# Moving the router of three mixture-of-experts layers out of its own block and into the feed-forward block

### What is the reference?

```python
def _L3_ffn_ref(x, Wg, W1, W2, W3):
    TOP_K = 2
    E = Wg.shape[0]
    scores = jnp.einsum('btd,ed->bte', x, Wg)
    topk_s, topk_i = jax.lax.top_k(scores, TOP_K)
    probs = jax.nn.softmax(topk_s, axis=-1)
    onehot = (topk_i[..., None] == jnp.arange(E)).astype(x.dtype)
    w = jnp.einsum('btk,btke->bte', probs, onehot)
    y = jnp.zeros_like(x)
    for e in range(E):
        h = jax.nn.silu(jnp.einsum('btd,hd->bth', x, W1[e])) * jnp.einsum('btd,hd->bth', x, W2[e])
        y = y + w[..., e:e + 1] * jnp.einsum('bth,dh->btd', h, W3[e])
    return y
```

### What does the change do?

The router's block is gone. Its tensors are a class made beside the feed-forward's, its loads are issued in the layer norm as before, and its work is spread over the feed-forward's block:

- TensorE: the logits come first, then gate and up of n = 0 and gate of n = 1; then the wait for the choice, the turning of the gates, a wait until they are copied, the spread of n = 0, and up and spread of n = 1.
- VectorE: the choice runs after the low parts of the first weights and the source, ahead of the first tile.
- ScalarE: the exponential follows the high parts; the copy of the gates follows the first SiLU.

```diff
-def router(k, name, experts, kind, top, loads_after):
+class Router:
...
+    def logits(self, pe):
+        k, E, s = self.k, self.E, self.s
+        pe.wait_ge(s["loaded"], 32)
+        for b in range(B):
+            for c in range(DC):
+                ins = pe.matmul(k.banks[0:S, 0, b * E:(b + 1) * E], k.xnT[:, c, b * S:(b + 1) * S], self.wr[:, c, :],
+                                start=c == 0, stop=c == DC - 1)
+        ins.then_inc(s["scored"], 1)
+
+    def turn(self, pe):
+        k, E, s = self.k, self.E, self.s
+        pe.wait_ge(s["split"], 1)
+        for b in range(B):
+            ins = pe.transpose(k.banks[0:2 * E, 1 + b // 4, (b % 4) * S:(b % 4 + 1) * S], self.parts[:, b, :],
+                               k.ident[0:S, 0:S])
+        ins.then_inc(s["turned"], 1)
+        pe.wait_ge(s["gates"], 1)
+
+    def exponentials(self, act):
+        s = self.s
+        if self.kind != "choice":
+            act.wait_ge(s["less"], 1)
+            act.activation(self.ex[:, :, :], self.ex[:, :, :], ACT.Exp).then_inc(s["exped"], 1)
+
+    def keep_gates(self, act):
+        k, E, s = self.k, self.E, self.s
+        act.wait_ge(s["turned"], 1)
+        act.copy(k.gates[0:2 * E, :].rearrange("e (g t) -> e g t", g=2), k.banks[0:2 * E, 1:3, 0:NT]).then_inc(s["gates"], 1)
...
-def feed_forward(f, src):
+def feed_forward(f, src, router=None):
...
             if experts:
                 pe.wait_ge(s["extra"], 16)
+                router.logits(pe)
...
-            rise(0, 0, 0, True)
-            rise(0, 0, 1, True)
+            risen_gate(0, 0, 0, True)
+            up_alone(0, 0, 0, True)
+            risen_gate(0, 0, 1, True)
+            if experts:
+                router.turn(pe)
+            spread(0, 0, 0, True)
+            risen_up(0, 0, 1, True)
             over_tiles(pe, tiles, tile)
...
                                    scale=f.sc_g[:, m:m + 1] if scales else OUT_SCALE).then_inc(s["silu"], 1)
+                    if experts and first and n == 0:
+                        router.keep_gates(act)
                     if not last and n == 0:
                         high_gu(*following, not first)
...
             high_dn(0, 0, False)
+            if experts:
+                router.exponentials(act)
...
             if scales:
                 dve.wait_ge(s["scaled"], 3)
+            if experts:
+                router.choose(dve)
             over_tiles(dve, tiles, tile)
...
-                router(k, name, experts, kind, top, f.first_loads)
-                feed_forward(f, k.xnT)
+                chooser = Router(k, inner, name, experts, kind, top)
+
+                def loads(sp):
+                    chooser.loads(sp)
+                    f.first_loads(sp)
+                layer_norm(k, loads)
+                feed_forward(f, k.xnT, router=chooser)
+                k.clear("router")
```

More of the change, by code:

```diff
@@ L1447, in cross_attention, with __init__, loads, choose @@
     k.clear("cross")
-def router(k, name, experts, kind, top, loads_after):
-    nc, a, E = k.nc, k.a, experts
-    with ExitStack() as ctx:
+class Router:
+    def __init__(self, k, ctx, name, experts, kind, top):
         def sb(nm, shape, dt=F32):
[L1459 to L1469, removed]
+            return ctx.enter_context(k.nc.sbuf_tensor(f"{name}_{nm}", shape, dt))
+        self.k, self.name, self.E, self.kind, self.top = k, name, experts, kind, top
+        E = experts
+        self.wr = sb("wr", [P, DC, E])
+        self.lower = sb("lower", [S, E, E])
+        self.score, self.ex = sb("score", [S, B, E]), sb("ex", [S, B, E])
+        self.gt, self.eq = sb("gt", [S, B, E, E]), sb("eq", [S, B, E, E])
+        self.rank, self.gate = sb("rank", [S, B, E]), sb("gate", [S, B, E])
+        self.best, self.total = sb("best", [S, B]), sb("total", [S, B])
+        self.high = sb("high", [S, B, E], F16)
+        self.parts = sb("parts", [S, B, 2 * E])
+        self.s = k.sems("router", ("loaded", "scored", "step", "less", "exped", "split", "turned", "gates"))
+    def loads(self, sp):
+        a, s = self.k.a, self.s
+        sp.dma_start(self.wr[:, :, :], a[f"{self.name}_wr"]).then_inc(s["loaded"], 16)
+        sp.dma_start(self.lower[:, :, :], a[f"lower{self.E}"]).then_inc(s["loaded"], 16)
+    def logits(self, pe):
[23 more added lines that the diff above has]
+        act.copy(k.gates[0:2 * E, :].rearrange("e (g t) -> e g t", g=2), k.banks[0:2 * E, 1:3, 0:NT]).then_inc(s["gates"], 1)
+    def choose(self, dve):
+        k, E, s, kind = self.k, self.E, self.s, self.kind
+        score, ex, gt, eq, rank, gate = self.score, self.ex, self.gt, self.eq, self.rank, self.gate
+        best, total, lower, high, parts = self.best, self.total, self.lower, self.high, self.parts
+        steps = Steps(dve, s["step"])
@@ L1471, in over_last @@
         def over_last(v):
             return v[:, :].unsqueeze(2).broadcast_to((S, B, E))
[L1474 to L1541, removed]
@@ L1542, in router, with ranks @@
-    k.clear("router")
+        def ranks(v):
+            own, others = v.unsqueeze(3).broadcast_to((S, B, E, E)), v.unsqueeze(2).broadcast_to((S, B, E, E))
+            steps.link(dve.tensor_tensor(gt[:, :, :, :], others, own, ALU.is_gt))
+            steps.link(dve.tensor_tensor(eq[:, :, :, :], others, own, ALU.is_equal))
+            steps.link(dve.tensor_tensor(eq[:, :, :, :], eq[:, :, :, :],
+                                         lower[:, :, :].unsqueeze(1).broadcast_to((S, B, E, E)), ALU.mult))
+            steps.link(dve.tensor_tensor(gt[:, :, :, :], gt[:, :, :, :], eq[:, :, :, :], ALU.add))
+            steps.link(dve.tensor_reduce(rank[:, :, :], gt[:, :, :, :], X, ALU.add))
+            steps.link(dve.tensor_scalar(rank[:, :, :], rank[:, :, :], float(self.top), None, ALU.is_lt))
@@ new lines, in choose @@
+        dve.wait_ge(s["loaded"], 32)
+        dve.wait_ge(s["scored"], 1)
+        steps.link(dve.tensor_copy(score[:, :, :].rearrange("s b e -> s (b e)"), k.banks[0:S, 0, 0:B * E]))
+        if kind != "choice":
+            steps.link(dve.tensor_reduce(best[:, :], score[:, :, :], X, ALU.max))
+            dve.tensor_tensor(ex[:, :, :], score[:, :, :], over_last(best), ALU.subtract).then_inc(s["less"], 1)
+            dve.wait_ge(s["exped"], 1)
+        if kind == "softmax_first":
+            steps.link(dve.tensor_reduce(total[:, :], ex[:, :, :], X, ALU.add))
+            steps.link(dve.reciprocal(total[:, :], total[:, :]))
+            steps.link(dve.tensor_tensor(score[:, :, :], ex[:, :, :], over_last(total), ALU.mult))
@@ new lines, in choose @@
+        ranks(score[:, :, :])
+        if kind == "choice":
+            steps.link(dve.tensor_copy(gate[:, :, :], rank[:, :, :]))
+        elif kind == "softmax_first":
+            steps.link(dve.tensor_tensor(gate[:, :, :], score[:, :, :], rank[:, :, :], ALU.mult))
+        else:
+            steps.link(dve.tensor_tensor(ex[:, :, :], ex[:, :, :], rank[:, :, :], ALU.mult))
+            steps.link(dve.tensor_reduce(total[:, :], ex[:, :, :], X, ALU.add))
+            steps.link(dve.reciprocal(total[:, :], total[:, :]))
+            steps.link(dve.tensor_tensor(gate[:, :, :], ex[:, :, :], over_last(total), ALU.mult))
@@ L1545, in over_tiles @@
+        steps.link(dve.tensor_copy(high[:, :, :], gate[:, :, :]))
+        dve.tensor_copy(parts[:, :, 0:E], high[:, :, :])
+        dve.tensor_tensor(parts[:, :, E:2 * E], gate[:, :, :], high[:, :, :], ALU.subtract).then_inc(s["split"], 1)
 def over_tiles(eng, tiles, tile):
@@ L1634, in rise, with risen_gate @@
             def rise(i, j, n, begin):
+                risen_gate(i, j, n, begin)
+                risen_up(i, j, n, begin)
+            def risen_gate(i, j, n, begin):
                 t = 2 * (2 * i + j) + n
@@ L1644, in rise, with up_alone, spread @@
                         [((j, c * P), (c, n * NT)) for c in range(DC)], True, True).then_inc(s["gate"], 1)
+            def up_alone(i, j, n, begin):
                 if not begin or n:
-                    pe.wait_ge(s["prod"], t)
+                    pe.wait_ge(s["prod"], 2 * (2 * i + j) + n)
                 product(5, f.gu_h, f.gu_l, f.src_h, f.src_l,
                         [((j, D + c * P), (c, n * NT)) for c in range(DC)], True, True).then_inc(s["up"], 1)
+            def spread(i, j, n, begin):
                 if experts:
                     if not begin or n:
-                        pe.wait_ge(s["hid"], t)
+                        pe.wait_ge(s["hid"], 2 * (2 * i + j) + n)
                     pe.matmul(k.banks[:, 6, 0:NT], f.expert_of[:, bass.ds((2 * i + j) * P, P)],
@@ L1654, in rise, with risen_up @@
                       .then_inc(s["spread"], 1)
+            def risen_up(i, j, n, begin):
+                up_alone(i, j, n, begin)
+                spread(i, j, n, begin)
             def fall(i, j, n, first, last):
```

### Where does the old version spend its time?

The page is one execution under the profiler, slowest core; times in us unless marked ns, Lnnn a source line. Parts: engine busy times, 40 slices in busy tenths (PEclk is TensorE's granted clock), DMA queues, the critical chain, the costliest instruction groups (busy, mean ns, idle before and its releaser), DMA issues. The chain is left out here.

```text
span 2699.6 us, 43627 instructions
## 1 busy us (share of the span) xinstructions
PE 2322.4 (86%) x15622; PEld 1231.7 (46%) x15622; DVE 1824.3 (68%) x2539; ACT 1154.9 (43%) x2422; POOL 1232.7 (46%) x695
## 2 busy tenths in 40 slices
PE   2688899996999889799999598889799999772778
PEld 2354344444555456344445354446344445341444
DVE  5665777764666767777774666657777775458665
ACT  2346445453444433255455244433245455333443
POOL 4350578783000445278788000654268788124410
PEclk9978899997999879799999699979799999885879
DMA  3012000001221011000000122011000000101011
GB/s 70 16 37 74 1 2 1 1 1 40 62 60 41 20 44 62 7 1 2 1 2 1 46 63 58 10 59 61 9 1 1 1 1 1 46 23 25 14 36 47
DMA packets 70410, 71.03 MB, mean 26 GB/s; under 512 B 34134, under 2 KB 51634, under 8 KB 69782
## 3 DMA queue, kind: packets, MB, share of 16 engines
q1 hardware_dynamic: 70238, 68.73, 8.9%
HBM read 65.86 MB, written 2.69 MB: 25 GB/s over the span
## 5 line engine op out<-in xcount | busy, mean ns | idle before, releaser
L1324 ACT ACTIVATE L_xattn_pr<-banks 128x400 f32<-128x400 f32 x1056 | 475.2, 501 | 551.6 <-PE banks L1236 542.0
L1353 DVE TENSOR_REDUCE L_xattn_top<-banks 128x4 f32<-128x1928 f32 x210 | 443.1, 2110 | 200.5 <-PE banks L1195 200.5
L1183 POOL TENSOR_TENSOR L_xattn_total_w<-L_xattn_total_w,L_xattn_pr 128x800 f32<-128x800 f32 x288 | 542.7, 1884 | 59.1 <-ACT L_xattn_pr L1324 38.4
L1248 PE MATMUL banks<-L_xattn_pr,kv_tok 128*64 128x400 f32 x2112 | 445.5, 501 | 0.4
L1236 PE MATMUL banks<-L_xattn_q_hh,kv_hl 128*64 128x400 f16 x2112 | 362.8, 340 | 2.8 <-ACT L_xattn_pr L1324 2.8
L1236 PE MATMUL banks<-L_xattn_q_l,kv_h 128*64 128x400 f16 x2112 | 357.6, 335 | 0.0
L414 POOL MEMSET L_attn_v<- 100x4096 f32 x3 | 10.5, 3514 | 482.0 <-POOLq L120 482.0
L1236 PEld LDWEIGHTS banks<-L_xattn_q_hh,kv_hl 128*64 128x64 f16 x2112 | 117.4, 108 | 237.9 <-ACT L_xattn_pr L1324 145.2
L1630 PE MATMUL banks<-L_ffn_src_h,L_ffn_gu_h 128*128 128x400 f16 x584 | 197.5, 338 | 14.5 <-DVE L_ffn_src_l L1779 14.4
L1630 PE MATMUL banks<-L_ffn_src_l,L_ffn_gu_h 128*128 128x400 f16 x584 | 197.2, 338 | 0.0
L1630 PE MATMUL banks<-L_ffn_src_h,L_ffn_gu_l 128*128 128x400 f16 x584 | 197.1, 337 | 0.0
(11 more groups left out here) (277 smaller groups left out, 4492.2 us busy)
## 6 DMA issues: line engine op xcount, KB each, us to landing
L_ffn_gu<-in_L_ffn_gu SPq DMA_DIRECT2D x73, 256.0 KB, 2.6
L_xattn_raw<-in_L_xattn_raw SPq DMA_DIRECT2D x32, 384.0 KB, 2.9
L_ffn_dn<-in_L_ffn_dn SPq DMA_DIRECT2D x65, 128.0 KB, 2.0
L_xattn_raw<-in_L_xattn_raw SPq DMA_DIRECT2D x16, 288.0 KB, 2.7
L_xattn_rkr<-in_L_xattn_rkr SPq DMA_DIRECT2D x48, 64.0 KB, 3.0
ctx_raw<-in_ctx SPq DMA_DIRECT2D x8, 352.0 KB
L_xattn_kct<-in_L_xattn_kct SPq DMA_DIRECT2D x16, 96.0 KB, 2.7
L_attn_wo<-in_L_attn_wo SPq DMA_DIRECT2D x4, 256.0 KB, 4.2
```

The costliest lines, as they stand in the source:

```text
L1183: pool.tensor_tensor(to, to, weights_of(LT * v + t), ALU.add).then_inc(sums, 1)
L1248: ins = pe.matmul(k.banks[DL * c:DL * (c + 1), PV, 0:NT], values, weights[:, c * NT:(c + 1) * NT], start=t == 0, stop=t == LT - 1)
L1324: act.activation(weights_of(u)[0:m, c * NT:(c + 1) * NT], k.banks[0:m, c, 0:NT], ACT.Exp)\
L1353: dve.tensor_reduce(top3[:, 4 * p:4 * p + n], k.banks[:, TOPS:TOPS + n, 0:TOP], X, ALU.max)\
```

### How long did it take before?

| what | value |
|---|---|
| median of three runs | 2699.3 us |
| profiled execution, its own time | 2701.35 us |
| its span | 2699.6 us |
| TensorE busy (PE) | 2322.4 us, 86% |
| VectorE busy (DVE) | 1824.3 us, 68% |
| ScalarE busy (ACT) | 1154.9 us, 43% |
| mean granted TensorE clock | 0.909 of full |

### Did it help?

The kernel now needs 0.92% less time.

The changed kernel takes 2673.4 us (median of 4 runs, 2670.2 to 2676.4) against 2698.4 us for the kernel before on the same chip (4 runs, 2697.1 to 2705.8): ratio 0.9908, 95% interval 0.9887 to 0.9929. That is 25.0 us less, with 19 to 30 us in the interval.

A forecast was written before the change was run, and what follows sets the result against it. The prediction saw one serial chain from layer norm to the feed-forward's full pace, with TensorE idle during the choice. Gross 22.6 us less 6 us coming back left 16 to 17 us net: 2682 us, range 2675 to 2689.

The forecast's parts named there:

- give-back: Part of the gross gain lost again behind the second up product, by half-clock restart and later pipeline filling: 6 us in all.
- The choice itself stays on the chain, and nothing is taken off it.: Router's choice on VectorE: the change takes nothing off it, only moves two other things off the serial chain.
- The 18 matmuls (first gate, first up, second gate product) fit beside the choice.: TensorE during the choice: 17 matmuls fill 5.40 us at half clock, fitting the 6.60 us choice, more easily layer 1's.
- The gross gain of 22.6 us: From the choice's end to the second up product, three layers: 8.2 + 7.2 + 7.2 us saved.
- 2.9 us left: After the choice, before the second up product: gates' turning and copy 2.40 us, one spread matmul with hand-over 0.5 us.
- A half-clock restart in each layer, 1.6 us: TensorE from the second up product on: about 10 matmuls at 0.33 instead of 0.17 us, 1.6 us a layer.
- a later filling of the pipeline, 0.5 us: In each layer's feed-forward, the pipeline of SiLU, multiplication and split fills later, costing 0.5 us a layer.
- The sum: Whole kernel: 22.6 us gross less 6 us coming back, 16 to 17 us net, giving 2682 us.
- if nothing else moves: Condition on the 16 to 17 us net gain; one barrier less in each layer might add some tenths.

The follow-up runs named there:

- first execution: The changed kernel's first profiled execution, against the kernel before: profiled time 2670.6 us, against 2701.35 us before.
- in the second: The changed kernel run and profiled once more with no edit: 2673.8 us (4 runs), ratio 0.9911 to the kernel before.

### Why the prediction missed: right in kind, its give-back too large

The main cause of the 25 us is that work which had stood in series with the router's choice now runs beside it. With only the first 18 matmuls put back behind the choice the kernel took 2691.7 us instead of 2673.8; with only the source's splits (into high and low parts) put back ahead of the logits it took 2683.6. In the traces the three mixtures went from 533.9 us (mean of three profiles) to 513.3 us (mean of two), 20.6 us less, and each repeated within 1.3 us. In the mixtures the first edit cost 14.0 us and the second 8.5, a little more than the 20.6 of both. One meeting of the engines less in each mixture, the other thing that changed, was not tried alone.

- **The choice itself stays on the chain, and nothing is taken off it.** Right. The choice ends 0.15 us later after the layer norm's square root than before (17.79 against 17.65 us in layer 3), and VectorE's busy time is unchanged (1823.5 against 1824.3 us).
- **The 18 matmuls (first gate, first up, second gate product) fit beside the choice.** Right in layers 3 and 1, where TensorE still waits 1.93 and 10.64 us for the choice. In layer 0 it was luck. There TensorE had waited only 5.06 us for the choice before, and 18 matmuls at half clock, 0.33 us each, take 6.0. In the first execution the clock rose after 11 of them and TensorE waited 0.36 us; in the second all 18 ran at half clock and the second up product started 0.74 us later behind the choice.
- **The gross gain of 22.6 us, by 2.9 us left from the end of the choice to the second up product.** Nearly right, a little small. In the first execution the gap is 2.00 us in layers 0 and 3 and 2.79 in layer 1, from 10.05, 11.07 and 10.08 in layers 0, 3 and 1 before: 24.4 us. Layer 0 varies with the clock by itself: its gap before was 11.27 us in an execution where 17 of the 18 ran at half clock. The 2.9 held where the clock was half; at full clock the turning of the gates takes 0.86 us and not 1.5.
- **A half-clock restart in each layer, 1.6 us, and a later filling of the pipeline, 0.5 us, 6 us in all.** This is the step that failed, with the words that TensorE "has waited and will probably run at half clock for a while from the second up product on". In layers 0 and 3 that did not happen: TensorE had waited only 0.36 and 1.93 us, the granted clock was still 1.00, and behind the second up product these layers gave back 0.36 and 0.24 us in all, not 2.1. I had carried the waits of before over (6.65 us in layer 3, at clock 0.50), though the change itself puts 18 matmuls into them. In layer 1 it did happen, and there the term was too small: 2.7 us were given back. It had been put at about 10 matmuls at half clock, where the trace before showed 17 of them in 5.40 us behind the wait; here again some 17 started at half clock, in 5.8 us. With TensorE kept busy through its wait there by 60 more matmuls the clock stayed full and the stage took 177.85 us instead of 181.0, which prices the restart at 3.2 us, the slower turning of the gates included.
- **The sum.** Forecast for the mixtures 5.1, 5.1 and 6.1 us, measured 7.5, 4.4 and 8.7 us: 4.3 us more. Of these, 3.0 are the give-back (3.3 us in place of three times 2.1) and 1.8 the gross gain (24.4 us in place of 22.6), less 0.5 by which the choices end later. That alone would have given about 2678 us (2698.4 - 20.6), inside the range; it took the rest as well to leave it. The other 4 to 5 us of the 25 are in no mixture. The forecast held "if nothing else moves", and other stages do move: the cross-attention of layer 0, the same code in every kernel here, took from 457.9 to 470.5 us in eight profiles. Whether the shorter mixtures help what follows them stays open. The self-attention of layer 1 was short (87.3 to 88.0 us) in all four profiles that have the products beside the choice and in one of the four that have not (90.9 to 91.4 us in the rest). Outside the mixtures before and after differ by 2.3 us in the mean, less than either scatters, and the interval of the measured gain (19 to 30 us) holds the 20.6 us alone. Over every run of the two kernels the means are 2697.7 us (24 runs) and 2673.8 us (8 runs), 23.8 us apart (95% interval about 21 to 27). So some 3 us more than the 20.6 is the likely size of the part in no mixture, and no run shows its cause.

The Trainium skill, page "TensorE: Matmul & The Clock Gate", Part 1, says that "the default state is throttled, and activity releases the throttle". The trace agrees: 0.50 after the 10.64 us wait of layer 1, 1.00 with that wait filled. The same part of the Trainium skill's page notes that the number of matmuls at half clock varies between runs of one kernel. The traces agree: of the first 18 matmuls of layer 0 in the changed kernel, 11 started at half clock in one execution and all 18 in another.

### What carries over to other kernels?

When one engine computes a choice that only a later product needs, put everything that does not need it between its input and its use, on the other engines; price it by the gap from the end of the choice to the first work that must follow it, which was 10 to 11 us here and became 2.0 to 2.8. Ask whether the work fits beside the choice at half clock too; in layer 0 it did not. Take the idle time before a restart from the new order, not from the old trace: the work moved into a wait can also keep TensorE's clock at full behind it, here in two layers of three. Before an effect of some us is put down to a change, profile both kernels again and look at stages that it does not touch.

### What did the runs show of the hardware that I had not expected?

- The clock stayed at full (2.4 GHz) over waits of 0.36 and 1.93 us and over the 0.91 us wait for the copied gates right behind. In the 10.6 us wait of layer 1 its mean was 0.75: it was 1.00 over the first 5.0 us and 0.50 (1.2 GHz) over the last 4.9. None of the waits told here begins at full clock and lasts between 2 and 10 us.
- The router's logits, 32 fp32 matmuls of 8 columns, show 5.47 us busy in layer 3 and the clock at 0.50 all through. The 18 wide matmuls right behind them started at half clock too. No run shows what about the logits left the clock there.
- 60 added matmuls made a stage 3.2 us shorter (177.85 against 181.0): they ran in a wait, and the clock read 1.00 through it and behind it.
- One self-attention stage of unchanged code took 87.5, 90.9 and 91.4 us in three executions of the same kernel. In the longest, TensorE's mean clock from 70 to 86 us into the stage was 0.68; in the shortest it was 0.98.
